# Expert weights in ten pieces, nine early expert tiles, and one stored row per token with two gathers a tile

### Which function is being tuned?

```python
x = x + xattn(layernorm(x), ctx)     # low-rank-adapted q, k, v, o; softmax over 257 context rows and 32 own rows
x = x + rwkv(layernorm(x))           # below
x = x + geglu_moe(layernorm(x))      # shared unit of 1024, and 1 of 8 experts of 1024

def rwkv(x):
    xn = ln1(x)                       # shift(t): row s holds row s-1 of the sequence, row 0 holds zeros
    k, v, r = (mix(xn, shift(xn), mu) @ W for ...)     # then a decaying weighted sum over time
    x = x + (r * wkv) @ Wo
    ei = ln2(x) * ln2_g + ln2_b
    probs = softmax(ei @ router_w)    # router_w: 256 x 8; the top 2 experts of each token are used
    exx = shift(ei)
    xk_e, xr_e = (ei * m + exx * (1 - m) for m in (cm_mu_k[e], cm_mu_r[e]))
    expert_out[e] = sigmoid(xr_e @ eWr[e]) * (relu(xk_e @ eWk[e]) ** 2 @ eWv[e])
    return x + moe                    # sum of the two experts' outputs with their normalized weights
```

### What does the change do?

Nine things change together:

- A normalized row is stored once, in a table where each sequence stands behind a zero row (4 stores a chunk instead of 5, half the bytes).
- The list holds two row numbers a token (its own row's, and that of the row before), and a tile issues two gathers of 128 rows of 1 KB in place of one of 2 KB.
- The weights are loaded in ten pieces, in steps 10, 14, 15, 16, 17 and 18, where it was five in steps 16 to 18.
- The early tiles are 9 (were 12), from chunks 0 to 7 (were 0 to 9).
- The tiles start one step earlier (step 19).
- Their list reads stand two steps earlier in SyncE's program (step 17, was 19).
- The scale and bias of the second norm are applied by ACT in the copy ahead of the router (two instructions, was one).
- The router's product with a row of ones, and the constants for it, fall away.
- PE forms the keys of a chunk ahead of the transposes of the attention output in each step.

```diff
-        rows_e = nc.dram_tensor("rows_e", [TOK, 2 * D], F32).ap()
+        rows_e = nc.dram_tensor("rows_e", [BATCH * SP1, D], F32)
+        seqs_e = rows_e.ap().rearrange("(b s) d -> b s d", s=SP1)
-        tab_e = nc.dram_tensor("tab_e", [T_ROWS, 1], I32).ap()
+        tab_e = nc.dram_tensor("tab_e", [T_ROWS, 2], I32).ap()
...
-        CUT = 10
-        TA = 12
+        CUT = 8
+        TA = 9
-        MOE_AT = G + LAG + 1
+        MOE_AT = G + LAG
...
@@ gather (GpSimd)
-                rows = rows_e[0:CUT * P, :] if n < TA else rows_e[:, :]
-                nc.gpsimd.indirect_dma_start(out=pair[:, n % NM], out_offset=None, in_=rows,
-                                             in_offset=bass.IndirectOffsetOnAxis(ap=pick[:, n], axis=0)
-                                             ).then_inc(m_got[n % NM], 16)
+                rows = (CUT if n < TA else G) * BG * SP1 - 1
+                for i in range(2):
+                    nc.gpsimd.indirect_dma_start(out=pair[:, n % NM, i * D:(i + 1) * D], out_offset=None,
+                                                 in_=rows_e.ap()[0:rows + 1, :],
+                                                 in_offset=bass.IndirectOffsetOnAxis(ap=pick[:, n, i:i + 1], axis=0)
+                                                 ).then_inc(m_got[n % NM], 16)
@@ store_normed (SyncE)
                 sp.wait_ge(po_ei, n + 1)
-                sp.dma_start(rows_e[n * P:(n + 1) * P, D:2 * D], ei[:, n % EI]).then_inc(ei_out[n % EI], 16)
                 for j in range(BG):
-                    r = n * P + j * S
-                    sp.dma_start(rows_e[r + 1:r + S, 0:D], ei[j * S:j * S + S - 1, n % EI]).then_inc(ei_out[n % EI], 16)
+                    sp.dma_start(seqs_e[n * BG + j, 1:SP1], ei[j * S:(j + 1) * S, n % EI]).then_inc(ei_out[n % EI], 16)
@@ the list reads (SyncE)
-                if s == MOE_AT - 1:
+                if s == MOE_AT - 2:
                     moe_pick(sp, range(TA))
@@ constants (GpSimd)
-                nc.gpsimd.iota(token[:], [[P, G]], base=0, channel_multiplier=1)
+                for j in range(BG):
+                    pool.drain()
+                    nc.gpsimd.iota(token[j * S:(j + 1) * S], [[BG * SP1, G], [1, 2]], base=j * SP1, channel_multiplier=1)
+                pool.drain()
@@ list_tokens (GpSimd)
-                                                 in_=token[:, n:n + 1], in_offset=None).then_inc(po_tab_a if n < CUT else po_tab, 16)
+                                                 in_=token[:, n], in_offset=None).then_inc(po_tab_a if n < CUT else po_tab, 16)
@@ router (PE)
-                nc.tensor.matmul(bPL[:, 3 * P:3 * P + E], ones_row[:], b2_row[:], start=True, stop=False)
                 for k in range(KD):
-                    last = nc.tensor.matmul(bPL[:, 3 * P:3 * P + E], zT3[:, n % 2, k], r_wg[:, k],
-                                            start=False, stop=k == KD - 1)
+                    last = nc.tensor.matmul(bPL[:, 3 * P:3 * P + E], zT3[:, n % 2, k], r_w[:, k],
+                                            start=k == 0, stop=k == KD - 1)
@@ order of a step (PE)
+                if k is not None:
+                    keys(k)
                 if c is not None:
                     out_T(c)
-                if k is not None:
-                    keys(k)
@@ norm_T (ACT)
-                nc.scalar.activation(zT3[:, n % 2].rearrange("p k t -> p (k t)"), bT[:, 0:D], ACT.Copy).then_inc(ac_zT, 1)
+                for k in range(KD):
+                    last = nc.scalar.activation(zT3[:, n % 2, k], bT[:, k * P:(k + 1) * P], ACT.Identity,
+                                                bias=b2_c[:, k:k + 1], scale=g2_c[:, k:k + 1])
+                last.then_inc(ac_zT, 1)
@@ weight loads (ACT's queue; KEY_F = 2312 and VAL_F = 2304 floats a partition)
-                if s == G:
-                    act.wait_ge(pe_s, G)
-                    load_kv(0, 6 * KD * FK, 2)
-                if s == G + 1:
-                    act.wait_ge(dv_o, G)
-                    load_kv(6 * KD * FK, (E + 5) * KD * FK, 3)
-                    load_r(0, 6, 0)
+                if s == 10:
+                    load_over_x(0, 4)
+                if s == 14:
+                    load_over_x(4, 6)
+                if G - 2 <= s <= G:
+                    act.wait_ge(pe_s, s)
+                    load_over_keys((s - 1) % N3)
+                if G - 1 <= s <= G + 1:
+                    act.wait_ge(dv_o, s - 1)
+                    load_over_values((s - 2) % N3)
                 if s == G + 2:
-                    act.wait_ge(dv_x1, G)
-                    load_kv((E + 5) * KD * FK, 2 * E * KD * FK, 4)
-                    load_r(6, E, 1)
+                    load_over_x(6, E)
+                    load_rest()
```

More of the change, by code:

```diff
@@ L147, in perceiver_block @@
         r_low = sb("r_low", [P, 1])
-        r_wg = sb("r_wg", [P, KD, E])
         zero_rows = sb("zero_rows", [BATCH, D])
@@ L159, in perceiver_block @@
         T_ROWS = (E * CAP_T + E) * P
-        b2_row = sb("b2_row", [1, E])
-        ones_row = sb("ones_row", [1, P])
         logits = sb("logits", [P, G, E])
@@ L172, in perceiver_block @@
         rank = sb("rank", [P, 2])
-        token = sb("token", [P, G], I32)
-        zero_tab = sb("zero_tab", [P, T_ROWS // P], I32)
+        token = sb("token", [P, G, 2], I32)
+        zero_tab = sb("zero_tab", [P, T_ROWS // P * 2], I32)
         lead = sb("lead", [P, G])
@@ L181, in perceiver_block @@
         expert1, place1 = sb("expert1", [P, NT1], I32), sb("place1", [P, NT1], I32)
-        pick = sb("pick", [P, NT1, 1], I32)
+        pick = sb("pick", [P, NT1, 2], I32)
         mu_e = sb("mu_e", [P, 3, 2, KD])
@@ L213, in perceiver_block @@
         ctx_sb = in_a.take(N3, BG * TC * D + D)
+        KEY_F, VAL_F = BG * KD * KW, BG * TC * D + D
+        assert in_a.at == N3 * (KEY_F + VAL_F) and N3 * KEY_F + VAL_F >= E * KD * FK
         early = in_a.take(EARLY)
@@ L278, in perceiver_block @@
         po_v0, po_p0, po_r0, po_v1, po_r1, po_m1, po_s1, po_t1, po_r2, po_xb = sems1("po_v0 po_p0 po_r0 po_v1 po_r1 po_m1 po_s1 po_t1 po_r2 po_xb")
-        ld_moe = [sem1(f"ld_moe{i}") for i in range(5)]
+        ld_moe_r, ld_moe_k, ld_moe_v = sems1("ld_moe_r ld_moe_k ld_moe_v")
         ei_out = [sem1(f"ei_out{i}") for i in range(EI)]
         zero_out, zero_tab_out = sems1("zero_out zero_tab_out")
[L283 to L286, removed]
+        pe_z, pe_k, pe_vv, pe_r, pe_x, pe_e, pe_l, pe_rank, pe_tot = sems1(
+            "pe_z pe_k pe_vv pe_r pe_x pe_e pe_l pe_rank pe_tot")
+        ac_zin, ac_xn, ac_eb, ac_e, ac_er, ac_z3, ac_zT, ac_lg = sems1(
+            "ac_zin ac_xn ac_eb ac_e ac_er ac_z3 ac_zT ac_lg")
         dv_dk, dv_aa, dv_ev, dv_den2, dv_rw, dv_x2, dv_mv, dv_mask, dv_prod, dv_slot, dv_map = sems1(
@@ L303, in perceiver_block @@
         ZERO_SET = 1
-        OUT_PER = 16 * (1 + BG)
+        OUT_PER = 16 * BG
         LAG = 3
         STEPS = G + LAG + 6
-        CUT = 10
-        TA = 12
+        CUT = 8
+        TA = 9
         assert 2 * CUT - E + 1 >= TA
-        MOE_AT = G + LAG + 1
+        MOE_AT = G + LAG
         MSTEPS = NT1 + 3
@@ L390, in turned @@
             def turned(n):
-                pe.wait_ge(m_got[n % NM], n // NM * 16 + 16)
+                pe.wait_ge(m_got[n % NM], n // NM * 32 + 32)
                 if n == 0:
@@ L417, in receptance @@
                     pe.wait_ge(dv_v, G)
-                    pe.wait_ge(ld_moe[0], 16)
-                    pe.wait_ge(ld_moe[1], 16)
+                    pe.wait_ge(ld_moe_r, 16 * 3)
                 need(pe, m_asig, n)
@@ L429, in down @@
                     pe.wait_ge(dv_ev, G)
-                    pe.wait_ge(ld_moe[3], 16)
-                    pe.wait_ge(ld_moe[4], 16)
+                    pe.wait_ge(ld_moe_k, 16 * 4)
+                    pe.wait_ge(ld_moe_v, 16 * 3)
                 pe.wait_ge(m_dsq, n + 1)
@@ L454, in copies @@
                     act.wait_ge(dv_x1, G)
-                    act.wait_ge(ld_moe[2], 16)
-                    act.wait_ge(ld_moe[3], 16)
+                    act.wait_ge(ld_moe_k, 16 * 4)
                 mapped(act, n)
@@ L598, in mix_sync @@
                     sp.wait_ge(po_mix, 1)
-                    sp.dma_start(rows_e.rearrange("(b s) d -> b s d", s=S)[:, 0, 0:D], zero_rows[:]).then_inc(zero_out, 16)
+                    sp.dma_start(seqs_e[:, 0], zero_rows[:]).then_inc(zero_out, 16)
                     sp.dma_start(tab_e.rearrange("(p f) o -> p (f o)", p=P), zero_tab[:]).then_inc(zero_tab_out, 16)
@@ L626, in time_mix_constants @@
                 nc.gpsimd.memset(w_tab[:], 0.0)
-                for k in range(KD):
-                    nc.gpsimd.tensor_scalar(r_wg[:, k], r_w[:, k], g2_c[:, k:k + 1], None, ALU.mult)
                 pool.wait_ge(wneg_done, 1)
@@ L640, in routing_constants @@
             def routing_constants():
-                nc.gpsimd.memset(ones_row[:], 1.0)
                 nc.gpsimd.memset(ones_m[:], 1.0)
@@ L850, in prob_T @@
```

(23 more changed lines are left out.)

### What does the profiler show before the change?

How to read it: one execution, slowest core, us unless ns; L and a number is a source line. 1 busy time by engine, 2 the same in 40 slices (tenths; PEclk the granted TensorE clock), 3 DMA queues, 4 the chain that set the end, 5 groups by cost and what they waited for, 6 DMA issues and landing times. The chain is left out here.

```text
span 992.0 us, 19225 instructions
## 1 busy us (share of the span) xinstructions
PE 875.1 (88%) x6342; PEld 783.0 (79%) x6342; DVE 445.2 (45%) x1253; ACT 310.3 (31%) x697; POOL 309.2 (31%) x566
## 2 busy tenths in 40 slices
PE   5899999988328898999958999986999999999995
PEld 4567777766318797999948999975999999999994
DVE  1279999988514556555523333345111111111113
ACT  1466666764114343455511111110111111111110
POOL 1435677765146222432213222220201001100005
PEclk9899999995558898999988999997999999999997
DMA  9865567318423232326211111110898997999715
GB/s 354 284 237 182 198 131 191 131 43 282 171 50 59 67 85 61 84 88 208 71 46 51 32 44 38 32 42 1 295 351 302 329 323 291 327 303 322 265 60 169
DMA packets 92031, 163.71 MB, mean 165 GB/s; under 512 B 12424, under 2 KB 71688, under 8 KB 89128
## 3 DMA queue, kind: packets, MB, share of 16 engines
q1 hardware_dynamic: 72288, 105.33, 31.6%
q10 hardware_dynamic: 12112, 37.82, 10.9%
q0 software_dynamic: 7552, 19.56, 8.1%
HBM read 146.08 MB, written 16.60 MB: 164 GB/s over the span
## 5 line engine op out<-in xcount | busy, mean ns | idle before, releaser
L1694 PEld LDWEIGHTS bank<-zT_f,we 128*128 128x128 f32 x1472 | 167.9, 192 | 1.8 <-ACT zT_f L1982 0.7
L1694 PE MATMUL bank<-zT_f,we 128*128 128x128 f32 x1472 | 168.2, 275 | 0.5 <-ACT zT_f L1982 0.5
L1711 DVE TENSOR_TENSOR hT_f<-bank,act_g 128x512 f32<-128x512 f32 x78 | 53.9, 692 | 229.2 <-PE bank L1694 209.5
L1703 ACT ACTIVATE act_g<-bank 128x512 f32<-128x512 f32 x78 | 46.6, 597 | 322.0 <-PE bank L1694 322.0
L1694 PE MATMUL bank<-zT_c,a_x 128*128 128x128 f32 x1024 | 122.7, 282 | 0.3 <-PEq L1524 0.3
L1694 PEld LDWEIGHTS bank<-zT_c,a_x 128*128 128x128 f32 x1024 | 120.5, 198 | 0.8 <-issue 0.7
L407 PE MATMUL bank<-arena_b,arena_a 128*128 128x128 f32 x624 | 82.7, 290 | 2.1 <-DVE hT L545 2.1
L1718 PE MATMUL bank<-we,hT_f 128*128 128x256 f32 x368 | 83.2, 379 | 0.0
L407 PEld LDWEIGHTS bank<-arena_b,arena_a 128*128 128x128 f32 x624 | 79.1, 206 | 2.7 <-DVE arena_b L537 2.7
L435 PE MATMUL bank<-arena_a,hT 128*128 x312 | 74.3, 381 | 0.7 <-DVE arena_a L551 0.7
L1718 PEld LDWEIGHTS bank<-we,hT_f 128*128 128x128 f32 x368 | 68.1, 190 | 8.3
(11 more groups left out here) (280 smaller groups left out, 1346.7 us busy)
## 6 DMA issues: line engine op xcount, KB each, us to landing
we<-in_W_dram SPq DMA_DIRECT2D x69, 1024.0 KB, 7.5
arena_a<-in_ctx_n_dram ACTq DMA_DIRECT2D x16, 1152.0 KB, 8.3
arena_a<-in_ctx_t_dram SPq DMA_DIRECT2D x16, 1028.0 KB, 9.8
rows_y<-arena_a ACTq DMA_DIRECT2D x39, 128.0 KB, 1.7
arena_a<-in_w_moe_dram ACTq DMA_DIRECT2D x1, 3584.0 KB, 16.6
arena_a<-in_w_moe_dram ACTq DMA_DIRECT2D x1, 3072.0 KB, 13.8
rows_f<-yr ACTq DMA_DIRECT2D x23, 128.0 KB, 6.3
rows_e<-arena_b SPq DMA_DIRECT2D x16, 128.0 KB
```

The source lines that it names most:

```text
L1694: last = nc.tensor.matmul(bank[half][:, f * P:(f + 1) * P], w12[:, i, k, col0:col0 + P], zT[:, k], start=k == 0, stop=k == KD - 1)
L1703: nc.scalar.activation(act_g[:, half], bU[half][:], ACT.Gelu).then_inc(self.ac_g, 1)
L1711: nc.vector.tensor_tensor(hT[:, parity, half * HH:(half + 1) * HH].rearrange("p f t -> p (f t)"), bG[half][:], act_g[:, half], ALU.mult).t ...
```

### How fast was the old version?

| | before |
|---|---|
| time, median of 3 runs | 997.61 us (996.91 to 998.09) |
| profiled execution: time, span | 993.73 us, 992.0 us |
| PE busy | 875.1 us (88%) |
| DVE, ACT, POOL busy | 445.2, 310.3, 309.2 us |
| mean granted PE clock | 0.927 |
| HBM read, written | 146.08 MB, 16.60 MB |

### Faster or slower?

The edit saved 3.0% of the run time.

| | before | after |
|---|---|---|
| median of 4 runs | 997.85 us | 968.88 us (966.67 to 974.05) |
| ratio, 95% interval | | 0.9704 (0.965 to 0.9759) |
| profiled execution: time, span | 993.73, 992.0 us | 968.24, 966.5 us |
| PE busy | 875.1 us | 858.7 us (89%) |
| ACT, POOL busy | 310.3, 309.2 us | 316.9, 346.8 us |

The time fell by 29 us, inside the range of 955 to 980 us. The kernel before took 989.6, 991.5 and 992.7 us in the median beside the later experiments; so those are read by their ratios to it, and by comparing kernels of about the same baseline.

What follows compares the result with a forecast made beforehand. At the handover to expert tiles PE was taken to be held by waiting, not its limit. Gains of 28.3 + 4.8 - 4 + 2, about 31 us, gave 966 us, 80% between 955 and 980 us.

Steps and rivals of the forecast that it cites:

- The stall: Handover from mixing to expert tiles: PE's 28.3 us stop, behind GpSimd's 26.2 us wait for the first list, falls away.
- Its reason: SyncE's queue: four shifted stores took 27.38 us to issue under weight loads; pieces, fewer stores, earlier reads bring reads near 235 us.
- One tile less to run alone: Tiles start one step earlier, so one more runs between the last mixing steps and one fewer alone: 4.8 us won.
- The extra gathers: Mixing steps with a tile: eight more gather issues of about 1 us by the overlap's end, 4 us lost on the path.
- the shorter stretch at half clock: PE's clock: a shorter stretch at half clock was put at 2 us won.
- a second gather: Where tiles run alone: it costs nothing, since GpSimd idles more than 1 us a tile.
- The shorter router product: Mixing steps: dropping the bias product saves PE 0.4 us a step, but DVE is as full there, so counted as nothing.
- The way to a slower kernel: Weights under mixing steps stretch stores and context loads, list late, second gather holds 39 tiles 1 us each: about 1,005 us; slower 0.03.

### Why was the prediction right in the outcome and wrong in one cause?

**The main cause.** The kernel is faster because SyncE's reads of the token lists for the first expert tiles no longer stand in its queue behind the stores of normalized rows, which had backed up. Those stores were slow by their form and many by their bytes: 31 rows of 1 KB each, moved at 22 to 25 GB/s, with every row stored twice. The change mends both, with stores of 32 rows that move in spikes of up to 172 GB/s, and each row stored once; given its earlier reads, either was enough. The form alone: with nothing but each 31-row store of the kernel before cut into 16 and 15 rows, the time went to 0.9855 of the kernel before (0.9763 to 0.9948; 976.63 us), and with 32-row stores of nearly the same bytes to 0.9844 (976.88 us). The bytes alone: the changed kernel with 31-row stores took 971.02 us, 0.9784. With neither it took 984.32 us, 0.9949, and that with one gather a tile. The whole change reached 0.9704, and 0.9785 when it was run again later.

The rest of the change pays only on top of good stores. With 31-row stores, everything else of it (weight loads in pieces, earlier lists and reads, the router's work) and one gather a tile won those 0.5%. With 32-row stores of the doubled rows and one gather the same gave 959.32 us, 0.9685, about 17 us below the kernels before with mended stores. The earlier lists and reads are the likely part, as they remove what was left of the wait (9.3 and 12.6 us in those two); the router's change and PE's order were never undone alone.

This fits what the Trainium skill says in "DMA: Bandwidth & Descriptors", section "Why a DMA increments its semaphore by 16 and not by 1": a copy issued by SyncE runs on the largest number of engines up to 16 that divides the row counts of both sides, and on the lowest-numbered ones. By that rule 31 rows go to one engine, always the same, 32 and 16 rows to sixteen, and 15 rows to fifteen. The traces agree on 31 and 32 rows: the packets of the 31-row stores came one after another, 42 ns apart, at 25 GB/s in total and with one small packet a store, those of four 32-row stores up to 13 at a time with 16 small packets a store. Which engine it is they do not show.

**The stall.** The prediction said that PE's 28.3 us stop, behind GpSimd's 26.2 us wait for the first list, would fall away, since the reads would start near 235 us and be needed at about 242. They started at 234.88, GpSimd took them up at 245.97, and no wait for them is left. That was right. But the stop was counted off whole, and 5.9 us of it stayed: GpSimd now issues six gathers there, 8.2 us up to its next work, where three took 3.8. PE's waits for that chain fell from 33.3 to 18.6 us in all.

**Its reason.** The list was said to be late because the four stores of shifted rows took 27.38 us to issue while the weights were in flight, so ten smaller weight loads, fewer stores and earlier reads would mend it. That was half right: the stores were the delay, the weights were not what had to change. With the five long loads put back the changed kernel took 969.44 us against 969.07 us; with the ten pieces alone the kernel before took 1.0027 of its time. Under the long loads the 31-row stores crept: 0.19 MB of SyncE's queue moved from 237.5 to 262 us, about 8 GB/s, where they drained at 25 GB/s later. The 32-row stores issued in time under the same five loads, in a median of 0.42 us each. Nor did the earlier reads do it by themselves (0.996 with the schedule alone, reads at 267 us). I counted stores, five against four, and did not look at how fast one moved, although 25 GB/s over a stretch with nothing else in flight was in the trace.

**Bytes count as well.** Storing each row once halves the bytes of a chunk's stores. In the changed kernel with its rows stored as 31 and the last rows apart, the queue was late until about 199 us, caught up, and the kernel took 971.02 us; with the doubled rows of before instead it took 984.32 us, though it then had one gather a tile, which is worth 9.75 us. So either remedy, 32 rows a store or half the bytes, gets the reads off in time, given the new schedule. Why half the bytes is enough is not settled. If all 31-row stores share one engine, as by the rule above, an estimate from the rates is that this engine carries, per chunk, 124 KB of 31-row stores and a sixteenth of 2.2 MB of keys and values, about 260 KB, which at 25 GB/s is 10 to 11 us of the 13 us that a step takes. With so little slack the 8 KB that the 128-row store adds, and what it waits for, can matter; no run here separates them.

**The terms.** One tile less to run alone was put at 4.8 us: right, tile 7 (counted from 0) came 23.3 us forward and the end of the mixing steps 18.55 us, so the tile gave 4.7. The extra gathers were put at 4 us and the shorter stretch at half clock at 2 us the other way. That is the term that was mis-sized: the end of the mixing steps came forward by 18.55 us where 28.3 had been counted, so 9.7 us were given back there, not 2. With one gather a tile and 32-row pair rows, the rest as changed, the mixing steps ended 6.0 us earlier and the whole kernel 9.75 us. The other 3.7 us of the 9.7 may be one more step that is tied to a tile, and the tile map of the early tiles, which DVE now makes in step 16, where PE waited 3.1 us for it; in step 18 of the kernel before it waited 1.0 us. Neither was run alone. Of the clock the traces show a mean of 0.950 instead of 0.927, and after tile 7 another 2.2 us were won; whether that is the clock was not tested.

**What was said to cost nothing.** Where tiles run alone, a second gather was to cost nothing. Tiles follow at 4.81 us with two gathers as at 4.82 us with one, but not at the switch to the lists of all chunks: two tiles took 15.6 us there, and 12.9 us with one gather and 32-row stores. The kernel before, with one gather, took 15.9 us, at a lower clock, so it is not settled whether that is the gather. The shorter router product was counted as nothing: the full steps of the pipeline from 147 to 187 us took 13.0 to 13.2 us, and 13.1 to 13.6 us before.

**The way to a slower kernel,** late lists all the same and 1 us more for each of 39 tiles, did not come about: the reads were on time and tiles alone kept their 4.8 us.

### What carries over to other kernels?

Look at the row count of every repeated DMA, and not only at its bytes: a shift that drops one row of 32 put the whole transfer on one engine here. Cutting it in two, or padding the table so that the row stays in, each took about 1.5% off. When a read is late, ask what stands ahead of it in the same issuing queue, and at what rate that drains in a stretch where nothing else runs. Price an added GpSimd operation where it stands between two engines that wait for it, here 1.3 us each, not by GpSimd's busy share. And judge an earlier place in a queue together with what stands ahead: the earlier reads alone won 0.4%.

### What did the runs show of the hardware that was not expected?

- A 31-row store of 1 KB rows moved at 22 to 25 GB/s with nothing beside it; four 32-row stores came in spikes of 131 to 172 GB/s.
- Under saturated DMA a 31-row store could hold its issuing queue: 20.5 us for one, 27.38 us for four. 32-row stores took a median of 0.42 us each, in the changed kernel with the ten loads and with the five.
- Loads on the same queue suffer too: the 1028 KB key loads took 19.1 us to land in the median of the six between 100 and 200 us in the kernel before (issue list of the DMA view), 10.0 us with nothing but the 31-row stores cut into 16 and 15 rows, and 7.6 us in the changed kernel.
- With 32-row stores, writing every row twice and gathering 2 KB once is 9.75 us faster here than writing it once and gathering 1 KB twice (959.32 against 969.07 us).
